# Softmax sums of one layer folded on GpSimd first, and a gelu cut in halves with its neighbours moved

### What is the reference?

```python
# layer 1 (x is the context, latents the output of layer 0)
h = jnp.concatenate([x, latents], axis=1)
q = (latents @ q_w + q_b).reshape(b, k_len, NH, DH)
kv = (h @ kv_w + kv_b).reshape(b, p + k_len, NH, DH, 2)
kmat, v = (kv[..., 0], kv[..., 1])
attn = jnp.einsum('bkhd,bnhd->bhkn', q, kmat) / DH
attn = jnp.where(full_mask[:, None, None, :], attn, -jnp.inf)
attn = jax.nn.softmax(attn.astype(jnp.float32), axis=-1)
attn_out = jnp.einsum('bhkn,bnhd->bkhd', attn, v).reshape(b, k_len, H)
attn_out = attn_out @ out_w + out_b + residual
out = rmsnorm(attn_out, postnorm_w)
out = jax.nn.gelu(out @ mlp_w1 + mlp_b1) @ mlp_w2 + mlp_b2
return out + residual
# layer 2: q from this, k and v from the context, 32 query heads over 8 key heads of 16,
# softmax(q k / 4 + mask) v, then @ Wo + bo, residual, layer norm; layer 3 follows
```

### What was edited?

In layer 1 the sums matmuls leave the value steps. GpSimd gets four fold steps per item: each adds the two 256-column halves of one P tile (two key tiles) for four heads, and every second one adds the result to the one before, in S. A new TensorE step, two per item, multiplies S with the ones once, into a bank of the ring A (banks 0 to 2); ScalarE copies it out from there, and its place and those of all that follows it are later by 0.06 to 0.17. The exponentials wait for the folds of the item before. In the MLP the gelu is two instructions of 2048 columns, at 0.8 and 0.9 instead of one at 0.93; the second product waits for the half that it reads and starts at 1.16 instead of 1.11. Layer 2's key projection, its split and the values' projection move from 3.36, 3.38 and 3.42 to 2.95, 3.0 and 3.03.

```diff
         out += [(2.28 + 0.2 * n + 0.05 * m, k("vals", 2 * n + m)) for n in range(4) for m in range(2)]
-        out += [(2.55, k("out", 0)), (2.95, k("out", 1)), (3.05, k("fetch")), (3.15, k("inv")), (3.2, k("spread"))]
+        out += [(2.3 + 0.2 * n, k("fold", n)) for n in range(4)]
+        out += [(2.72 + 0.4 * n, k("sums", n)) for n in range(2)]
+        out += [(2.55, k("out", 0)), (2.95, k("out", 1)), (3.2, k("fetch")), (3.3, k("inv")), (3.35, k("spread"))]
         if h:
-            out += [(3.35, k("f0")), (3.47, k("f1", 0)), (3.54, k("f1", 1)), (3.6, k("f1b")), (3.7, k("guess"))]
-            out += [(3.72 + 0.02 * n, k("newton", n)) for n in range(3)] + [(3.8, k("f2"))]
+            out += [(3.48, k("f0")), (3.58, k("f1", 0)), (3.65, k("f1", 1)), (3.7, k("f1b")), (3.78, k("guess"))]
+            out += [(3.79 + 0.02 * n, k("newton", n)) for n in range(3)] + [(3.86, k("f2"))]
...
-            out += [(0.11 + 0.1 * j, k("fc1", j)) for j in range(8)] + [(0.93, k("gelu")), (0.9, k("lload"))]
-            out += [(1.11 + 0.1 * j + 0.05 * (j // 4), k("fc2", j)) for j in range(8)]
+            out += [(0.11 + 0.1 * j, k("fc1", j)) for j in range(8)] + [(0.8, k("gelu", 0)), (0.9, k("gelu", 1)), (0.9, k("lload"))]
+            out += [(1.16 + 0.1 * j + 0.02 * (j // 4), k("fc2", j)) for j in range(8)]
             out += [(2.2, k("cload")), (2.82, k("xt", 0)), (2.86, k("xt", 1))]
-            out += [(3.36, k("kproj")), (3.38, k("ksplit")), (3.42, k("v")), (3.62, k("mkload")), (3.75, k("mk")),
+            out += [(2.95, k("kproj")), (3.0, k("ksplit")), (3.03, k("v")), (3.62, k("mkload")), (3.75, k("mk")),
...
                 P, cut = t.P[j // 2], slice(256 * (kt % 2), 256 * (kt % 2) + 256)
                 for m in range(4):
                     hd = 4 * g + m
-                    e.matmul(PS[32 * m:32 * m + 32, 6, 0:256], t.V[i % 3][:, kt, hd * 32:hd * 32 + 32], P[:, m, cut], start=(kt == 0), stop=(kt == 3), tile_position=(0, 32 * m),
-                             skip_group_check=True)
-                for m in range(4):
-                    x = e.matmul(PS[32 * m:32 * m + 32, 6, 256:512], ones[:, :], P[:, m, cut],
+                    x = e.matmul(PS[32 * m:32 * m + 32, 6, 0:256], t.V[i % 3][:, kt, hd * 32:hd * 32 + 32], P[:, m, cut],
                                  start=(kt == 0), stop=(kt == 3), tile_position=(0, 32 * m), skip_group_check=True)
                 x.then_inc(q.sem("pe.vals", st), 1)
+            elif kind == "1.sums":
+                q.wait_ge("pool.fold", step("1.fold", i, 2 * j + 1))
+                bank = q.bank_empty(st)
+                for m in range(4):
+                    x = e.matmul(PS[32 * m:32 * m + 32, bank, 0:256], ones[:, :], t.S[j][:, m, :], start=True, stop=True,
+                                 tile_position=(0, 32 * m), skip_group_check=True)
+                x.then_inc(q.sem("pe.sums", st), 1)
...
-                q.wait_ge("act.gelu", step("2.gelu", 2 * b))
+                q.wait_ge("act.gelu", step("2.gelu", 2 * b, part // 2))
...
             elif kind == "1.sc":
                 q.wait_ge("pe.vals", step("1.vals", i - 1, 2 * j + 1))
+                q.wait_ge("pool.fold", step("1.fold", i - 1, j))
                 q.wait_ge("pe.sc", st)
                 for m in range(4):
                     e.activation(t.P[j][:, m, :], PS[:, GROUP[m], :], ACT.Exp, scale=1.0 / 32).then_inc(q.sem("act.exp", st), 1)
             elif kind == "1.out":
                 q.wait_ge("pe.vals", step("1.vals", i, 4 * j + 3))
-                q.wait_ge("put", step("1.out", i, 0) if j else step("1.out", i - 1, 1))
-                e.activation(t.SS[:, :], PS[:, 6, 256:512], ACT.Copy).then_inc(q.sem("act.sums", st), 1)
                 q.wait_ge("pe.f1", step("1.f1", 2 * b - 3, 1))
                 q.wait_ge("act.f1", step("1.f1b", 2 * b - 3))
                 e.activation(t.AT[b % 2][:, 2 * h + j, :], PS[:, 6, 0:256], ACT.Copy).then_inc(q.sem("act.vals", st), 1)
+            elif kind == "1.sums":
+                q.wait_ge("put", step("1.sums", i, 0) if j else step("1.sums", i - 1, 1))
+                q.wait_ge("pe.sums", st)
+                e.activation(t.SS[:, :], PS[:, COUNTS.bank[st], 0:256], ACT.Copy).then_inc(q.sem("act.sums", st), 1)
...
             elif kind == "2.gelu":
-                q.wait_ge("act.fc1", step("2.fc1", 2 * b, 7))
-                e.activation(t.H1[:, :, :], t.H1[:, :, :], ACT.Gelu_apprx_tanh).then_inc(q.sem("act.gelu", st), 1)
+                x = t.H1[:, 8 * j:8 * j + 8, :]
+                q.wait_ge("act.fc1", step("2.fc1", 2 * b, 4 * j + 3))
+                e.activation(x, x, ACT.Gelu_apprx_tanh).then_inc(q.sem("act.gelu", st), 1)
...
+            elif kind == "1.fold":
+                g, half = divmod(j, 2)
+                q.wait_ge("pe.sums", step("1.sums", i - 1, g))
+                q.wait_ge("act.exp", step("1.sc", i, j))
+                to = t.S2 if half else t.S[g]
+                x = e.tensor_tensor(to[:, :, :], t.P[j][:, :, 0:256], t.P[j][:, :, 256:512], ALU.add)
+                x.then_inc(q.sem("pool.fold", st), 1)
+                if half:
+                    q.wait_ge("pool.fold", st, less=1)
+                    e.tensor_tensor(t.S[g][:, :, :], t.S[g][:, :, :], t.S2[:, :, :], ALU.add).then_inc(q.sem("pool.fold", st), 1)
```

More of the change, by code:

```diff
@@ L251 @@
     "1.v": ["pe.v", "dve.v"], "1.smax": ["pe.smax"] + 4 * ["dve.smax"], "1.rows": ["dve.rows"], "1.turn": ["pe.turn", "act.turn"],
-    "1.sc": ["pe.sc"] + 4 * ["act.exp"], "1.vals": ["pe.vals"], "1.out": ["act.sums", "act.vals"], "1.inv": ["dve.inv"],
+    "1.sc": ["pe.sc"] + 4 * ["act.exp"], "1.vals": ["pe.vals"], "1.fold": ["pool.fold"], "1.fold1": ["pool.fold"], "1.fold3": ["pool.fold"], "1.sums": ["pe.sums", "act.sums"], "1.out": ["act.vals"], "1.inv": ["dve.inv"],
     "1.f0": ["pool.f0"], "1.f1": ["pe.f1", "dve.f1", "dve.f1b"], "1.f1b": ["act.f1"], "1.newton2": ["dve.newton"],
@@ L300 @@
 }
-JOINS = {("0.mrow", "ks"), ("0.sout1", "put"), ("1.out1", "put"), ("2.out1", "put"), ("3.out1", "put")}
+JOINS = {("0.mrow", "ks"), ("0.sout1", "put"), ("1.sums1", "put"), ("2.out1", "put"), ("3.out1", "put")}
 FILLS = {"0.proj": ("A", "dve.rest"), "0.v": ("A", "dve.v"), "0.smax": ("A", "dve.smax"), "0.turn": ("A", "act.turn"),
@@ L523, in build_program @@
             P2, P3 = sb("P2", [128, 4, 512]), sb("P3", [128, 4, 512])
-            sb("room0", [128, 1024])
+            S0 = sb("S0", [128, 4, 256])
             sb("for_rows", [128, 664])
@@ L529, in build_program @@
             P1 = sb("P1", [128, 4, 512])
-            sb("room2", [128, 2048])
+            l1.S, l1.S2 = [S0, sb("S1", [128, 4, 256])], sb("S2", [128, 4, 256])
             A1, L1 = sb("AT1", [128, 4, 256]), sb("LAT1", [128, 2, 512])
@@ L1637, in sync_sums @@
             if kind == y + "fetch":
-                q.wait_ge("put", step(y + ("sout" if y == "0." else "out"), i, 1))
+                q.wait_ge("put", step(y + ({"0.": "sout", "1.": "sums"}.get(y, "out")), i, 1))
                 q.wait_ge("rec", step(y + "inv", i - 2))
@@ L1715, in sync1 @@
                     e.dma_start(t.KX[b % 2][32 * m:32 * m + 1, :], t.MB[b % 2][0:1, :]).then_inc(q.sem("mrow", st), 16)
-            elif kind == "1.out":
+            elif kind == "1.sums":
                 q.wait_ge("spread", step("1.spread", i - 4))
@@ L1757, in sync2 @@
                 q.wait_ge("pe.vals", ("1.vals", B - 1, 1, 3))
+                q.wait_ge("pool.fold", ("1.fold", B - 1, 1, 1))
                 e.dma_start(t.X[b % 4][:, :, :], tokens(x1[b])).then_inc(q.sem("inl", st), 16)
```

### What does the profiler show before the change?

One profiled execution on the slowest core, in us unless ns is written; L12 is line 12 of the kernel. 1 busy time (PEld: TensorE's weight loads), 2 busy tenths in 40 slices (PEclk: granted clock), 3 DMA queues, 4 the chain that ended last, 5 costly groups with the idle time before them and its releaser, 6 DMA issues. The chain is left out here.

```text
span 3401.4 us, 42637 instructions
## 1 busy us (share of the span) xinstructions
PE 2862.4 (84%) x15392; PEld 1333.0 (39%) x15392; DVE 1857.7 (55%) x4546; ACT 1330.2 (39%) x2320; POOL 647.2 (19%) x594
## 2 busy tenths in 40 slices
PE   4888888877999999998889898986657888888895
PEld 1222222224555555555555455542222333333332
DVE  3777777723333333311445555656777866667641
ACT  0555555542333333322333333232214544554562
POOL 1566666651000000000000000001110101000000
PEclk7999999988999999999999999997778999999997
DMA  4444444221001101112223223233243223223210
GB/s 96 99 96 97 97 96 97 68 95 35 8 27 54 56 29 33 63 44 75 48 47 70 61 46 65 57 68 76 59 101 82 70 57 85 70 68 75 59 38 19
DMA packets 182339, 220.00 MB, mean 65 GB/s; under 512 B 40841, under 2 KB 135665, under 8 KB 175985
## 3 DMA queue, kind: packets, MB, share of 16 engines
q1 hardware_dynamic: 170064, 189.74, 24.2%
q0 software_dynamic: 6016, 20.98, 1.8%
q10 hardware_dynamic: 6048, 6.56, 0.6%
HBM read 146.90 MB, written 51.64 MB: 58 GB/s over the span
## 5 line engine op out<-in xcount | busy, mean ns | idle before, releaser
L1248 DVE TENSOR_REDUCE l_M<-PS 128x1 f32<-128x512 f32 x512 | 329.0, 680 | 169.1 <-PE PS L720 168.7
L1474 DVE TENSOR_REDUCE l_M<-PS 128x1 f32<-128x512 f32 x512 | 334.5, 682 | 138.7 <-PE PS L960 135.6
L1187 ACT ACTIVATE l_P<-PS 128x512 f32<-128x512 f32 x512 | 286.5, 598 | 252.8 <-PE PS L970 234.5
L1547 POOL TENSOR_TENSOR l_S<-l_P 128x512 f32<-128x512 f32 x256 | 326.4, 1307 | 56.6 <-ACT l_P L1043 56.6
L1043 ACT ACTIVATE l_P<-PS 128x512 f32<-128x512 f32 x512 | 276.3, 599 | 138.2 <-PE PS L729 134.7
L1313 DVE TENSOR_REDUCE l1a_M<-PS 128x1 f32<-128x512 f32 x256 | 158.9, 682 | 254.3 <-PE PS L782 254.3
L960 PE MATMUL PS<-l_KS,l_QS 97*128 97x512 bf16 x512 | 205.0, 411 | 101.5 <-DVE l_M L1474 70.3
L720 PE MATMUL PS<-l_KS,l_QS 97*128 97x512 bf16 x512 | 205.1, 411 | 79.4 <-DVE l_M L1248 40.7
L1380 DVE CUSTOM_DVE_ANT_0 l_JK<-PS,l_MK 128x256 f32<-128x256 f32 x512 | 195.7, 419 | 124.2 <-PE PS L890 121.5
L855 PE MATMUL PS<-l_w_mlp_w,l_H 128*128 128x512 f32 x512 | 240.2, 615 | 14.2 <-ACT l_H L1130 7.2
L1152 ACT ACTIVATE l_P<-l_P 128x1024 f32<-128x1024 f32 x128 | 134.6, 1056 | 273.6 <-DVE l_P L1394 272.4
(11 more groups left out here) (242 smaller groups left out, 4605.0 us busy)
## 6 DMA issues: line engine op xcount, KB each, us to landing
l_QS<-q_scratch SPq DMA_DIRECT2D x128, 128.0 KB, 5.6
q_scratch<-l_T SPq DMA_DIRECT2D x96, 128.0 KB
l_QS<-q_scratch SPq DMA_DIRECT2D x32, 384.0 KB, 4.8
k_scratch<-l_T SPq DMA_DIRECT2D x96, 128.0 KB
l_KS<-k_scratch SPq DMA_DIRECT2D x32, 384.0 KB
l_QS<-q_scratch SPq DMA_DIRECT2D x32, 256.0 KB, 5.6
l_KS<-k_scratch SPq DMA_DIRECT2D x32, 256.0 KB
l_RB<-l_recs SPq DMA_DIRECT2D x32, 256.0 KB
```

The source lines that it names most:

```text
L1187: e.activation(t.P[quad % 4][:, m, :], PS[:, COUNTS.bank[st], :], ACT.Exp, scale=0.25).then_inc(q.sem("act.exp", st), 1)
L1248: e.tensor_reduce(t.M[i % 2][:, qt, hd:hd + 1], PS[:, COUNTS.bank[st], :], AX.X, ALU.max).then_inc(q.sem("dve.smax", st), 1)
L1474: e.tensor_reduce(t.M[i % 2][:, qt, hd:hd + 1], PS[:, COUNTS.bank[st], :], AX.X, ALU.max).then_inc(q.sem("dve.smax", st), 1)
L1547: x = e.tensor_tensor(t.S[j % 2][:, m, :], t.P[2 * j % 4][:, m, :], t.P[(2 * j + 1) % 4][:, m, :], ALU.add)
```

### How fast was the old version?

| what | value |
|---|---|
| time, median of 3 runs | 3415.44 us |
| time of the profiled execution | 3403.19 us |
| its span | 3401.4 us |
| TensorE busy | 2862.4 us, 84% |
| VectorE busy | 1857.7 us, 55% |
| ScalarE busy | 1330.2 us, 39% |
| GpSimd busy | 647.2 us, 19% |
| mean granted TensorE clock | 0.921 |
| sums matmuls of layer 1 (L821) | 1024 instructions, first at 827.4 us, last at 1492.8 us |
| gelu (L1130) | 8 instructions and 8 table loads, 1478.1 to 2222.1 us |

### What did the forecast say?

The prediction took TensorE to bound layer 1 (busy 99.11 of 100 us), layer 2 less tightly. Folds 38 us plus gelu 25 us made 63 us less, likeliest 3352 us, range 3325 to 3385 us.

### What happened to the run time?

New time over old: 0.9744, so faster.

The changed kernel takes 3327.46 us (median of 4 runs, 3318.4 to 3333.86) against 3414.82 us before (4 runs). The ratio is 0.9744, with a 95% interval of 0.972 to 0.9768: 87 us less. The forecast was 3352 us, or 63 us less. The profiled execution took 3318.4 us.

What follows compares the result with a forecast made beforehand.

Steps and rivals of the forecast that it cites:

- 38 us for the folds: Layer 1, TensorE: 55 us of sums matmuls leave, 14 us return plus some 3 us for separate starts; net 38 us.
- 25 us for the gelu: Layer 2: gelu in halves ahead of the exponentials frees about 25 us of TensorE's 34.6 us wait at the value products.
- nothing for the key projection: Layer 2: moving the key projection earlier takes its transfers out of the queries' way; no gain was put on it.
- The count of the matmuls: Layer 1: 128 groups of four sums matmuls, 0.43 us each, leave TensorE; 32 such groups come back.
- its way to a loss: Layer 1: late reciprocal or fold on GpSimd's queue, TensorE waits 4 us per half, loses clock: 64 us, about 3430 us; slower 0.04.

### Why was the prediction right in direction and short in size?

The forecast was 3352 us with a range of 3325 to 3385; 3327.46 us is faster, as forecast, and just inside. The sum of 63 us was made of 38 us for the folds, 25 us for the gelu and nothing for the key projection. Measured were 28.5 us for the folds alone, 24.8 us for the gelu alone and, once the gelu is moved, 36.8 us for the key projection.

**The main cause of what was gained is the MLP's part, 61.6 of the 87 us.** With the gelu in halves and the early key projection alone, layer 1 left as it was, the kernel took 3352.4 us against 3413.95 us. TensorE had waited 32.9 us for layer 2's exponentials, because a gelu of 3.6 us and a table load on each side stood between two of them; with both parts it waits 1.0 us.

**That the gelu held up the exponentials was right; that the 25 us came out so closely was in part luck.** The halves alone gave 24.8 us. But of the 32.9 us of waits at the value products 12.6 us were left, and the scores' waits for the turned maxima (11.6 us) and for VectorE (8.6 us, 1.3 us left) went too, which the forecast had not counted; new waits for issue and for GpSimd (18.6 us) and 7.5 us more of busy time took back the rest. One whole gelu, placed earlier and with the second product later by 0.05 as with the halves, gave 18.8 us with 27.7 us of those waits left. So much of the gain may be the place and not the cut; the intervals of the two overlap.

**"The earlier key projection takes its transfers out of the queries' way; I put nothing on it" was the step that failed.** Alone the move gave 16.3 us, together with the gelu's 61.6 - 24.8 = 36.8 us. And it isn't the transfers: with the projections' matmuls moved and the split and its transfers left in place, the gelu untouched, the ratio was 0.9957, against 0.9956 with all of it moved. What counts is 3.8 us of matmuls per batch that need nothing from ScalarE's exponentials and now fill the time in which TensorE had stood still for them. The wait at the value products fell from 32.9 to 8.4 us by that alone. The old profile had both numbers, the hole of some 5 us and the projections' length; the prediction read the move by its transfers and did not ask what it fills.

**The two add more than their parts, by 20 us, give or take 12 us by the three intervals.** The key projection alone brings new waits of 14.4 us, as its copies on ScalarE queue behind the whole gelu; with the halves placed earlier these are 3.8 us. But that isn't where the surplus lies: TensorE's idle time in the stretch of the second product just adds up (90.5 us before, 55.0 with the gelu alone, 79.6 with the key projection alone, 45.1 with both). What does not add up is its busy time: 707.8 us before, 715.3 us at a granted clock of 0.95 with the gelu alone, 709.6 us at 0.97 with the key projection alone and 704.5 us at 0.97 with both, for 2950 to 2960 recorded matmuls in each. So in these traces the two together save 12.6 us of busy time that the parts don't. The clock may be part of it, but before, at 0.95 too, the busy time was 7.5 us less than with the gelu alone; the cause was not isolated.

**The folds were forecast 38 us and gave 28.5 us alone** (25 us by the trace, to the first matmul of the second product). The count of the matmuls was right: in a batch of layer 1 at full clock TensorE's busy time fell from 83.4 to 78.2 us, 5.2 us where 38 / 8 = 4.75 us were forecast. Two things took it back. One is that GpSimd runs in order: one fold per batch stood behind a store that waited for VectorE, and the sums matmuls waited 1.8 us for it, 13.1 us in all, where a wait of 0.9 us for VectorE had been. So a batch fell from 84.3 us to 80.0 us at best. The other is the clock: behind that wait it fell in four of the six whole batches of the kernel with the folds alone, and in three of six in the whole change, to 0.98 over the batch, and these took 81.7 us. The same wait in the other batches cost no clock, and why is open. The prediction had named wait and clock only as its way to a loss, with 4 us in every half; the wait came with less than half of that, once per batch. Its 3430 us for that case are also more than its terms give: 3352 + 64 = 3416 us, and what the clock would add was not worked out.

**That wait was not simply to be had back.** With the store placed behind the fold the waits fell to 2.5 us, but the kernel took 3329.72 us, no less than the 3327.46 us with the wait. The fold then ran beside VectorE's small operations and held two of them up, by 2.1 and 2.0 us, and the scores came 1.5 us late; the one whole batch of that trace at full clock took 80.1 us, as with the wait. In the other five the clock fell, and they took 81.8 to 83.1 us.

### What carries over to other kernels?

When a long operation of another engine makes a hole for TensorE, look for matmuls that depend on nothing in the hole and place them there. Here this gave 16.3 us, earlier placing and halving of the long operation 24.8 us, and the two together 61.6 us. When work moves to GpSimd, price not only its time but its neighbours (here the wait of 1.8 us behind the store, and the hold of 2.1 us): what stands ahead of it in its queue, and which VectorE operations on SBUF run beside it. A wait that is taken away has to be checked by the length of the whole stretch, not by the wait's own row.

### What did the runs show of the hardware?

- A GpSimd add of two SBUF operands can hold a VectorE operation until its own end: 2.25 us instead of 0.16 us for an operation of two columns with both inputs in SBUF, and 2.21 us instead of 0.17 us for a one-input one, in each of six batches. VectorE's reductions, which read PSUM here, were untouched: 682 ns on average before, in the whole change and with the store moved. The Trainium skill, page "SBUF — State Buffer", section "Who interferes with whom", states an exclusive lock on a port pair that VectorE and GpSimd share, kept for the whole instruction, for VectorE operations with two SBUF inputs or in a two-port mode, and not for reductions. The trace agrees for the two held operations, whose ends lie within 0.03 us of the adds' ends; no reduction here reads SBUF.
- The granted clock dipped in layer 1 of the kernels with folds, once per batch in some batches, while in the kernel before it stayed at full speed from 830 to 1370 us. In the kernel with the store behind the fold a window of 5 us read 0.66 of full speed; at half speed (1.2 instead of 2.4 GHz) that is (1 - 0.66) x 2 x 5 = 3.4 us. It came after scores that had been held up by 1.5 us, and cost the key projection 1.7 us (5.40 instead of 3.70 us). In the whole change the same 0.66 was read behind a wait of 1.8 us for GpSimd. Neither is enough for a fall: the same hold in one batch and the same wait in three went by at 1.00.
- Eight executions of one kernel spread from 3380.78 to 3400.76 us, and ten of another from 3382.62 to 3405.87 us, so that parts of 5 us are not told apart here.
